# A sparse gated MLP on eight cores: another split of the top-k count between two engines, and four transpose buffers for two

## The diff under test

The first 4,608 columns of a row are counted by VectorE instead of the first 3,840, so that ScalarE counts 6,400 instead of 7,168. The number of PSUM buffers for transposes goes from two to four, and two PSUM tensors that nothing used (du0, du1) go. Four matmuls get a name in the instruction record.

```diff
-SEL_L = 3840
+SEL_L = 4608
 SEL_R = I - SEL_L
 K_TOP = I // 2
 K_EFF = float(K_TOP) - SEL_R / 2.0
...
         quad = [en(nc.psum_tensor(f"q{i}", [128, 512], F32)) for i in range(4)]
-        duo = [en(nc.psum_tensor(f"du{i}", [128, 512], F32)) for i in range(2)]
-        pt16 = [en(nc.psum_tensor(f"pt{i}", [128, 128], F16)) for i in range(2)]
+        pt16 = [en(nc.psum_tensor(f"pt{i}", [128, 128], F16)) for i in range(4)]
+        NPTB = 4
...
             def pt_wait(i):
-                if i >= 2:
-                    tensor.wait_ge(aPT, i - 1)
+                if i >= NPTB:
+                    tensor.wait_ge(aPT, i - (NPTB - 1))
...
-                        tensor.transpose(pt16[i % 2][:, :],
+                        tensor.transpose(pt16[i % NPTB][:, :],
                                          xn16[:, k * 128:(k + 1) * 128],
                                          eye16[:, :]).then_inc(pLT, 1)
...
+                                mm.annotate("mm_gate")
...
                         tensor.transpose(
-                            pt16[i % 2][:, :],
+                            pt16[i % NPTB][:, :],
                             S[:, m * I + kt * 128:m * I + (kt + 1) * 128],
                             eye16[:, :]).then_inc(pST, 1)
...
-                        scalar.copy(out=dst, in_=pt16[i % 2][:, :]
+                        scalar.copy(out=dst, in_=pt16[i % NPTB][:, :]
                                     ).then_inc(aPT, 1)
```

More of the change, by code:

```diff
@@ L433, in _ @@
                                     start=(k == 0), stop=False))
+                                mm.annotate("mm_base")
                         gj += 1
@@ L474, in _ @@
                                     start=(k == 0), stop=(k == KT - 1)))
+                                mm.annotate("mm_up")
                                 if k == KT - 1:
@@ L508, in _ @@
                                     start=(k == 0), stop=(k == IT - 1)))
+                                mm.annotate("mm_down")
                                 if k == IT - 1:
@@ L530, in _ @@
                                    k * 512 + (m + 1) * 128],
-                            in_=pt16[i % 2][:, :]).then_inc(aPT, 1)
+                            in_=pt16[i % NPTB][:, :]).then_inc(aPT, 1)
                         napt[0] += 1
```

## What the kernel has to compute

```python
def _L0_attn_ref(x, w_gate, w_up, w_down):
    s = silu(einsum('bsh,ih->bsi', x, w_gate))       # H = 4096, I = 11008
    _, idx = top_k(-abs(s), k=I // 2)                # the smaller half ...
    s = s with those entries set to 0                # ... of each row goes
    s = s * einsum('bsh,ih->bsi', x, w_up)
    return einsum('bsi,hi->bsh', s, w_down)

def _L0_ffn_ref(x, ...):                             # O = 4096
    base = einsum('bsd,od->bso', x, W_base) + b_base
    ...                                              # 8 experts of rank 16
    return base + moe

xn = layernorm(x)
x = x + _L0_attn_ref(xn, ...) + _L0_ffn_ref(xn, ...)
```

## Where the time went without the edit

| what | value |
|---|---|
| time, median of 2 runs | 6101.03 us (6093.58 to 6108.48) |
| time of the profiled execution | 6093.85 us |
| span of the profiled core (core 7, the slowest) | 6092.3 us |
| TensorE matmul busy | 4446.2 us (73%) |
| ScalarE busy | 1337.9 us (22%) |
| VectorE busy | 1204.6 us (20%) |
| ScalarE's counting pass, line 588, 144 times | 902.9 us, 6270 ns each |
| VectorE's counting pass, line 763, 144 times | 606.5 us, 4212 ns each |
| transposes of S, line 483, 688 times | 154.6 us busy |
| share of the chain that ended last: TensorE, ScalarE, VectorE, DMA | 64%, 11%, 8%, 7% |

### Profiler output for the unedited kernel

One profiled execution on the slowest core, in us unless ns is written; L12 is line 12 of the kernel. 1 busy time (PEld: TensorE's weight loads), 2 busy tenths in 40 slices (PEclk: granted clock), 3 DMA queues, 4 the chain that ended last, 5 costly groups with the idle time before them and its releaser, 6 DMA issues.

```text
span 6092.3 us, 51351 instructions; the slowest of 8 cores (6064.1 to 6092.3 us)
## 1 busy us (share of the span) xinstructions
PE 4446.2 (73%) x20408; PEld 1987.0 (33%) x20408; DVE 1204.6 (20%) x1928; ACT 1337.9 (22%) x1522; POOL 546.5 (9%) x640
## 2 busy tenths in 40 slices
PE   5999745530699968787859998455406999687978
PEld 2444412210344433333324444122102444333433
DVE  2000154366200000000020001543662000000000
ACT  2000164477100040000020001654772000410000
POOL 0111100000011100010101111000000111001100
PEclk9999977765899968898969999777658999688989
DMA  6999944630799928999959999446306999379999
GB/s 118 147 146 147 115 71 71 90 53 0 103 144 145 144 37 124 152 140 147 147 119 147 147 146 118 65 71 95 54 0 98 143 144 144 43 120 156 145 150 143
DMA packets 669369, 683.02 MB, mean 112 GB/s; under 512 B 31184, under 2 KB 651728, under 8 KB 668112
## 3 DMA queue, kind: packets, MB, share of 16 engines
q0 software_dynamic: 631120, 612.61, 73.2%
q1 hardware_dynamic: 38016, 67.13, 3.5%
HBM read 1267.07 MB, written 25.17 MB: 212 GB/s over the span
## 4 chain that ended last, share of the span: by engine, by line
PE 64%; ACT 11%; issue 9%; DVE 8%; DMA 7%; SPq 1%; DVEq 0%; ACTq 0%; POOL 0%; POOLq 0%
PE q L370 19%; PE q L504 19%; PE q L468 18%; ACT sc L588 8%; PE q L427 6%; DMA xs<-x 3%; PE pt L483 2%; DVE st L751 2%; DVE S L809 1%; ACT S L609 1%; DMA wst<-wdT 1%; DMA ffn_scr<-ffst 1%; DMA ovr<-x 1%; DVE lns L647 1%; DVE S L801 1%
## 5 line engine op out<-in xcount | busy, mean ns | idle before, releaser
L468 PE MATMUL q<-wst,xT 128*128 128x512 f16 (+1 forms) x5632 | 1226.2, 376 | 625.3 <-DVE S L809 573.4
L504 PE MATMUL q<-wst,S 128*128 128x512 f16 x4128 | 1151.5, 387 | 210.4 <-DVE ovr L828 210.4
L370 PE MATMUL q<-wst,xT 128*128 128x512 f16 (+1 forms) x5632 | 1219.9, 375 | 25.7 <-ACT S L537 9.7
L468 PEld LDWEIGHTS q<-wst,xT 128*128 128x128 f16 x5632 | 549.3, 98 | 1302.6 <-issue 694.3
L588 ACT ACTIVATE sc<-ovr,st 128x7168 f16<-128x7168 f16 x144 | 902.9, 6270 | 261.3 <-DVE st L788 221.8
L427 PE MATMUL q<-wst,xT 128*128 128x512 f16 x2048 | 490.2, 402 | 407.7 <-ACT ffst L573 265.9
L370 PEld LDWEIGHTS q<-wst,xT 128*128 128x128 f16 x5632 | 548.7, 98 | 696.7 <-issue 86.2
L504 PEld LDWEIGHTS q<-wst,S 128*128 128x128 f16 x4128 | 410.7, 99 | 727.6 <-issue 263.5
L763 DVE TENSOR_SCALAR_CACHE_REDUCE sc<-ovr,st 128x3840 f16<-128x3840 f16 x144 | 606.5, 4212 | 70.6 <-ACT sc L588 53.1
L504 PE MATMUL q<-wst,sc 128*128 128x512 f16 x1376 | 533.1, 387 | 23.3 <-DVE ovr L828 17.4
L427 PEld LDWEIGHTS q<-wst,xT 128*128 128x128 f16 x2048 | 207.3, 102 | 689.9 <-issue 474.9
(11 more groups left out here) (79 smaller groups left out, 1155.4 us busy)
## 6 DMA issues: line engine op xcount, KB each, us to landing
wst<-wgT POOLq DMA_DIRECT2D x168, 1024.0 KB, 10.7
wst<-wuT POOLq DMA_DIRECT2D x168, 1024.0 KB, 10.7
wst<-wdT POOLq DMA_DIRECT2D x160, 1024.0 KB, 11.7
wst<-wbT POOLq DMA_DIRECT2D x64, 1024.0 KB, 11.7
ovr<-x SPq DMA_DIRECT2D x8, 2048.0 KB, 8.8
xs<-x SPq DMA_DIRECT2D x64, 256.0 KB, 5.8
y<-ovr SPq DMA_DIRECT2D x64, 256.0 KB, 5.3
wst<-wdT POOLq DMA_DIRECT2D x16, 768.0 KB, 9.4
```

The costliest lines, as they stand in the source:

```text
L370: mm = mark(tensor.matmul(quad[m][:, 0:wl], xT[:, k * 512 + m * 128: k * 512 + (m + 1) * 128], wst[:, slot * SLOTB + kk * wl: slot * SLOTB ...
L468: mm = mark(tensor.matmul(quad[m][:, 0:wl], xT[:, k * 512 + m * 128: k * 512 + (m + 1) * 128], wst[:, slot * SLOTB + kk * wl: slot * SLOTB ...
L504: mm = mark(tensor.matmul(quad[m][:, 0:512], lhs, wst[:, slot * SLOTB + kk * 512: slot * SLOTB + (kk + 1) * 512], start=(k == 0), stop=(k ...
```

## A guess before measuring

Neither touched stretch was taken as bound by TensorE: ScalarE's count paced the selection, and waiting for ScalarE to empty two buffers paced the transposes. 6101 - 84 - 115 - 10 = 5892 us, range 5850 to 5960.

## On the chip

The kernel now needs 3.6% less time.

The changed kernel takes 5879.53 us (median of 11 runs) against 6109.66 us (10 runs of the kernel before). The ratio is 0.964, with a 95% interval of 0.9626 to 0.9654; it leaves out the executions in which one die ran at a lower granted clock than the other and took some per cent longer, while the two medians hold them. The profiled executions took 5882.66 us (span of the slowest core 5881.1 us) and 6093.85 us.

The account below looks back on a forecast made before the run.

Parts of the forecast that it names:

- the iteration of the selection would fall by 0.65 us: Selection: moving 768 elements takes ScalarE to about 5.62 us and VectorE to 5.05 us; the 8.09 us iteration falls about 0.65 us.
- the way to lose that the prediction named: Selection: VectorE, sharing SBUF, stretches its pass beyond ScalarE's; with no buffer gain, about 6110 us; chances 0.06 within 2%, 0.01 slower.
- beside the base product three of four iterations are exposed: Selection beside base product: TensorE waits for four evictions per 54 us window, then ScalarE for TensorE, hiding one iteration in four.
- The term of 84 us for 128 exposed iterations: Selection: of 144 iterations 128 are exposed, each about 0.65 us shorter, saving 84 us.
- The term of 115 us for the transposes of S: Transposes ahead of the down product: 0.387 us each falls to 0.22 us; 688 x 0.167 = 115 us saved.
- The prediction's own figure for the trip round one buffer shared by four: Transposes ahead of the down product: one buffer's 0.77 us trip, spread over four, is 0.19 us each.
- the allowance on top of it: Transposes ahead of the down product: 0.22 us each was expected, although the shared trip gave 0.19 us.
- The way to gain nothing that it named: Transposes: four buffers gain nothing as ScalarE takes 0.38 us per copy; about 6110 us; chances 0.06 within 2%, 0.01 slower.
- The 10 us for the last 32 transposes of each layernorm: Layernorms: the last 32 transposes of each give 5 us per chunk, 10 us in all.
- 209 us forecast: Whole kernel: the savings of 84, 115 and 10 us, taking 6101 to 5892 us.

## Review

### Why the prediction was right, and which terms of it were mis-sized

The main cause of the measured 3.6% is the depth of the transpose pipeline ahead of the down product. With two PSUM buffers 344 transposes took 133 us per chunk, with three 88.9, with four 67.5: each buffer comes back after about 0.78 us, and the buffers share that. Both chunks together give 131 us of the 212 us between the mean spans of the eight cores. The other split of the count, which lets ScalarE count 6,400 columns instead of 7,168 in each of the 144 bisection iterations, gives 75 to 78 us (with the split alone, the stretch from the last gate matmul to the first transpose of S was 39.2 and 38.4 us shorter). Measured alone, four buffers gave a ratio of 0.9783 and the split one of 0.988, which multiply to 0.9666, against 0.964 for both.

Point by point:

- That the iteration of the selection would fall by 0.65 us, with ScalarE still the later engine: right. The iteration went from 8.09 to 7.45 us. ScalarE's pass took 5.63 us (5.62 forecast) and VectorE's 5.01 us (5.05 forecast). So the way to lose that the prediction named, a VectorE pass stretched by ScalarE beside it, did not come: 768 more columns cost VectorE 5012 - 4212 = 800 ns, 1.04 ns each, and in the first iteration of a row tile, where it counts alone, it took the same 5.01 us.
- That beside the base product three of four iterations are exposed (they lengthen the stretch) and the fourth is hidden by the product: right. Three windows followed in the chain of waits came 54.9 us apart before and 52.8 us after, 2.0 us less, which is three times 0.65.
- The term of 84 us for 128 exposed iterations was mis-sized: it measured 75.5 us in the changed kernel and 77.6 us with the split alone. The step that failed is that all iterations were taken as alike. The first iteration of each row tile runs the two counts one behind the other, because VectorE waits for ScalarE's first count, and it went from 12.36 to 12.52 us. With 61 gaining and 4 losing iterations per chunk the sum is 61 x 0.645 - 4 x 0.16 = 38.7 us per chunk, 77 in all, as with the split alone. (65 exposed of 72, since there are seven waits of ScalarE for a base window in each chunk.) The 2 us that the changed kernel lacks of this are within what the stretch differs from core to core (1411.9 to 1417.9 us). With that wait exchanged for the one on the absolute values, the first iteration took 7.43 us and the two stretches lost 20.5 and 18.9 us more. The trace of the kernel before had it: 5.99 us idle in front of the second pass, where later ones show 1.72 us or less.
- The term of 115 us for the transposes of S, at 0.22 us each, was mis-sized on the safe side: they took 0.196 us, which is 131 us. The prediction's own figure for the trip round one buffer shared by four, 0.77 / 4 = 0.19 us, was the right one, and the allowance on top of it, for which it gave no reason, was not needed. The way to gain nothing that it named, a copy of 0.38 us whatever is ready, did not come either: ScalarE took a copy every 0.196 us with four buffers, and every 0.17 us, its own rate, when the four accumulators of the products, empty at that point, made it eight (59.0 us for 344).
- The 10 us for the last 32 transposes of each layernorm: right, 5.9 us in the first chunk and 4.6 in the second.
- Not foreseen: the four transposes of the experts' input come out without waiting for ScalarE, and the base product starts 30 us earlier in each chunk. It gave nothing. With these transposes alone held to two buffers, the start moved back from 30.9 to 60.5 us after the gate product and the stretch stayed at 1413 to 1415 us, because ScalarE takes the first base result only in iteration 8 of the first row tile.
- The two misses had opposite signs: the split gave 8 us less and the transposes 16 us more than forecast, and the down products, where nothing was changed, took 7 us more. A part of the closeness is luck: 209 us forecast against 212 between the mean spans, or 5892 us against 5879.53.

The Trainium skill, "Perfetto Trace Analysis", section Optimization Strategy, says that the same gap repeating on an engine that should be saturated can mean too few buffers for the next tile. The traces agree: the 0.33 us gap after each pair became 0.16 us after each triple and was gone with four. That the gap is gone does not mean that the wait is: with four and with eight, too, TensorE started into a buffer 0.144 us after the copy out of it had ended. The Trainium skill, "PSUM — Partial Sum Buffer", section "PSUM bank collisions raise a hardware error", states that two engines must not be in one bank in the same partitions at once; by that rule each tile in flight wants a bank of its own. No run here shows what happens otherwise.

### What to carry to other kernels

When two engines hand small tiles to each other through a ring of buffers, measure the trip of one buffer (from one use to the next, 0.77 us here) and the distance of two neighbours within a burst on the slower of the two engines (0.17 us between two of ScalarE's copies; TensorE started transposes 0.126 us apart while buffers were free). In these runs the time per tile was the trip divided by the buffers until it met that distance: two, three and four buffers gave 0.387, 0.258 and 0.196 us, and eight 0.172. When work is moved between two engines that run side by side, look for the iterations in which they do not, by their odd idle time in the timeline; there the sum counts and not the later one. And an engine that starts earlier gives nothing where the consumer's program order sets the pace: here the base product started 30 us earlier, and ScalarE evicted its results only from iteration 8 on.

### What the runs showed of the hardware

TensorE's granted clock stayed at 0.53 in the transposes of S even where TensorE was busy for 65.57 of 67 us with them; it was 0.52 where it was busy for 74.08 of 133 us. Of the two levels, that is 1.2 GHz for nearly all of the stretch; the up product ahead of it had a granted clock of 1.00 in the kernel before (2100 to 2168 us), which is 2.4 GHz. Filling the gaps did not bring the clock back. The rates of 0.387 to 0.172 us above are therefore rates at the lower level. The 0.126 us are not: they stand in the first 2 us of the stretch, where the granted clock was 0.88 (2128.90 to 2130.90 us with eight banks), and it was 0.50 from 2134 us on. At what distance TensorE alone would start transposes at the lower level stays open; no run shows it.

A transpose is shown with 0.26 us and a copy with 0.27 us, and yet within a burst both engines turned out one every 0.17 us. With eight banks a copy is even shown with 0.86 us, at the same 0.17 us from end to end. These durations are those of overlapping instructions: a rate is to be read from the distance of starts or ends, and a duration that grows shows that the engine has fallen behind. The Trainium skill, "TensorE: Matmul & The Clock Gate", section "Part 4: PE-mode transpose", gives about 275 ns for one transpose in a kernel's context (128x128, bf16); the 263 to 265 ns here (medians, f16) are near it.
